# A reordered front, fills moved between the path rounds, and three differences for p's fill on GpSimd

## What was changed

Front: the coupling load is issued only after GpSimd has issued its second gather; the row index is computed in fewer VectorE operations; and the blends of the gathered rows are interleaved with the coarse march instead of following it.

Rounds: the seven `bridge` matmuls of each half, which added up the driven increments in PSUM, become seven GpSimd operations on a 16-bit tile `bridge` in SBUF and one matmul for each half. The reference point for the coupling sums is taken in round 1 instead of round 2, its matmuls are split (one chunk in round 1, three in round 2), and ScalarE copies them out after the last round. The drive part of the sweep's base is put into PSUM in round 0. `fill_p(1)` now stands directly behind `fill_p(0)`, in front of the fill of q. The conversion of the coupling to 16 bits goes from VectorE in rounds 1 and 2 to VectorE before and in round 0 (three chunks) and GpSimd (one chunk). `p_bump`, `p_part` and `p_low` of the last round are made by GpSimd instead of VectorE.

Sweep: one of the two `mean` operations of each half in the last stage is folded into a constant, and the two sums that begin `y` stand behind the second coarse correction instead of in front of it.

GpSimd still gives the second `consts_set` with the last instruction of its stream. The declarations of tiles and semaphores are left out below.

```diff
 K = T // L
 KB = K // NB
 ROUNDS_ON_PATH = 4
-REFERENCE = 2
+REFERENCE = 1
 MARCH = 2
 SPAN = T // MARCH
 PER_SPAN = K // MARCH
...
 
 POINT_SHARE = [scaled(r) for r in REACH[:3]]
 OWN_LIFT = scaled(1.0 + REACH[0])
+OWN_LAST = scaled(MEAN_SHARE + REACH[3])
 LAST = scaled((MEAN_SHARE * (OWN_LIFT - REACH[0] + 2.0 * BEGIN * POINT_SHARE[1] + 0.5 * BEGIN * POINT_SHARE[2]) - 1.0) / BEGIN)
 
 SHIFT = ALPHA / BETA
...
 P_REST = sum(a - b for a, b in zip(P_ON_Q, P_HALF))
 
 
-WARM_UP, WARM_CHANGE = 24, 8
+WARM_UP = 24
+ASKED_FIRST = 1
 
 
 SWEEP_BOUND = 8e-2
...
             for b, cs in sets:
                 sp.dma_start(x_t[:, cs], x[:, cs]).then_inc(x_loaded[b], 16)
             sp.dma_start(eye[:], identity).then_inc(eye_loaded, 16)
+            sp.wait_ge(gather_asked, 1)
             for b, cs in sets:
                 sp.dma_start(coup[:, cs], coupling[:, cs]).then_inc(coup_loaded[b], 16)
 
...
                     a.activation(by_half(less_sum), halves(of_drive), ACT.Copy, scale=-L * DT).then_inc(less_sum_ready, 1)
                 if r == REFERENCE:
                     a.activation(tanh_ref[:], pair[:, :, 1:], ACT.Tanh, scale=0.5).then_inc(tanh_ref_ready, 1)
-                    act.wait_ge(ref_summed, 1)
-                    a.activation(sums_ref[:], of_ref, ACT.Copy).then_inc(ref_ready, 1)
+            act.wait_ge(ref_summed, 1)
+            a.activation(sums_ref[:], of_ref, ACT.Copy).then_inc(ref_ready, 1)
 
             def take_p(h):
                 act.wait_ge(p_fill_ready, h + 1)
...
                     m = t.matmul(of_lean[:, c], lean_eye[j][:], drive_half[:, c, eighths(j)], start=c == j == 0, stop=c == NC - 1 and j == L - 1)
                 m.then_inc(cells_driven, 1)
 
-            def bridge(h, runs):
-                to = in_cells(filled[h], 0)
-                rows = in_cells(drive_half, h)
-                if runs[0] == 0:
-                    t.matmul(filled[h], nought[:], drive_half[:, :, steps(h)], start=True, stop=False)
-                for i in runs:
-                    t.matmul(to[:, :, :, i + 1:], step_eye[:], held(rows[:, :, :, i:i + 1], NC, KB, L - 1 - i), start=False, stop=False)
-
             def shares(to, steps_of, last):
                 cells = to.rearrange("p c (k j) -> p (c k) j", j=L)
                 rise = steps_of.rearrange("p c k -> p (c k)").unsqueeze(2).unsqueeze(3)
...
                         m = t.matmul(level[:, :, j:j + 1], bump_eye[j - 1][:], rise, start=False, stop=True)
                 m.then_inc(p_fill_ready, 1)
 
-            def base(h):
+            def base_of_drive(h):
                 t.matmul(sums[h], eye[:], drive[:, :, steps(h)], start=True, stop=False)
+
+            def base_of_reference(h):
                 t.matmul(in_cells(sums[h], 0), eye[:], held(sums_ref[:, :, h * KB:(h + 1) * KB].unsqueeze(3), NC, KB, L), start=False, stop=False)
+
+            def reference_sums(chunks):
+                for c in chunks:
+                    for j in range(NC):
+                        m = t.matmul(of_ref[:, c], coup[:, j, P * c:P * (c + 1)], tanh_ref[:, j], start=c == j == 0, stop=c == j == NC - 1)
+                return m
 
             pe.wait_ge(eye_loaded, 16)
             pe.wait_ge(lean_eyes_ready, 1)
...
                 t.matmul(into, p_eye[:], p_sum[:, :, 1:], start=False, stop=True).then_inc(sums_w_ready, 1)
                 if r == 0:
                     drive_of_cells(NC - 1)
+                    for h in range(NB):
+                        base_of_drive(h)
+                elif r == 1:
                     pe.wait_ge(fill_eyes_ready, 1)
-                    bridge(0, range(L - 1))
-                elif r == 1:
+                    pe.wait_ge(bridged, L - 1)
                     pe.wait_ge(less_sum_ready, 1)
-                    shares(filled[0], less_sum[:, 0], False)
-                    bridge(1, range(2))
-                elif r == 2:
-                    bridge(1, range(2, L - 1))
-                    shares(filled[1], less_sum[:, 1], False)
+                    for h in range(NB):
+                        t.matmul(filled[h], step_eye[:], bridge[:, :, steps(h)], start=True, stop=False)
+                        shares(filled[h], less_sum[:, h], False)
                     pe.wait_ge(tanh_ref_ready, 1)
                     for b in range(SETS):
                         pe.wait_ge(coup_loaded[b], 16)
                     pe.wait_ge(twice_lean_ready, 1)
-                    for c in range(NC):
-                        for j in range(NC):
-                            m = t.matmul(of_ref[:, c], coup[:, j, P * c:P * (c + 1)], tanh_ref[:, j], start=c == j == 0, stop=c == j == NC - 1)
-                    m.then_inc(ref_summed, 1)
+                    reference_sums(range(1))
+                elif r == 2:
+                    reference_sums(range(1, NC)).then_inc(ref_summed, 1)
                 else:
                     pe.wait_ge(p_low_ready, 1)
                     pe.wait_ge(p_part_ready, 1)
                     pe.wait_ge(p_bump_ready, 1)
-                    pe.wait_ge(sweep_eyes_ready, 1)
+                    pe.wait_ge(bump_eyes_ready, 1)
                     fill_p(0)
+                    pe.wait_ge(ref_ready, 1)
+                    fill_p(1)
             pe.wait_ge(q_part_ready, 1)
             for h in range(NB):
                 shares(filled[h], q_part[:, h], True).then_inc(fill_ready, 1)
-            pe.wait_ge(ref_ready, 1)
-            base(0)
-            fill_p(1)
-            base(1)
+            for h in range(NB):
+                base_of_reference(h)
+            pe.wait_ge(sweep_eyes_ready, 1)
 
             pe.wait_ge(consts_set, 2)
             with pe.While(keep_on(pe)):
...
                                 pe.wait_ge(point_half_ready[h], i)
                                 t.matmul(into, p_of_q[k - 1][i][:], point_half[i - 1][:, h], start=False, stop=False, skip_group_check=True)
                         if k == 0 and h == 0:
-                            pe.wait_ge(half_ready, NC * SETS)
+                            pe.wait_ge(half_ready, NC)
                         pe.wait_ge(shift_ready[h], k + 1)
                         for c in range(NC):
                             for j in range(NC):
...
 
                 for h in range(NB):
                     pe.wait_ge(q_end_ready[h], 1)
-                    base(h)
+                    base_of_drive(h)
+                    base_of_reference(h)
 
                 pe.wait_ge(p_miss_ready, NB)
                 for j in range(CELL):
...
             for j in range(PER_SPAN):
                 m = g.memset(ramp[:, j:j + 1], (2 * j + 1) / PER_SPAN)
             m.then_inc(ramped, 1)
-            g.memset(nought[:], 0.0)
+            in_cell = bridge[:].rearrange("p c (k j) -> p c k j", j=L)
+            g.memset(in_cell[:, :, :, 0], 0.0)
             g.memset(again[:], 1)
             g.memset(left[:], float(SWEEPS))
 
...
             for c in range(NC):
                 g.indirect_dma_start(out=near_rows[:, c], out_offset=None, in_=table,
                                      in_offset=bass.IndirectOffsetOnAxis(ap=row[:, c:c + 1], axis=0)).then_inc(gathered[c], 16)
+                if c == ASKED_FIRST:
+                    pool.sem_inc(gather_asked, 1)
 
             def scaled_eye(to, scale):
                 return g.tensor_scalar(to[:], eye[:], float(scale), None, ALU.mult)
...
                     g.memset(array[:, :, 0:1], 0.0)
             for j in range(1, L // 2 + 1):
                 scaled_eye(bump_eye[j - 1], -j * (L - j) / L / L)
-            scaled_eye(eye_half, 1.0)
+            scaled_eye(eye_half, 1.0).then_inc(bump_eyes_ready, 1)
+
+            pool.wait_ge(drive_half_ready, NC)
+            g.tensor_copy(in_cell[:, :, :, 1], drive_half[:, :, eighths(0)]).then_inc(bridged, 1)
+            for j in range(2, L):
+                pool.wait_ge(bridged, j - 1)
+                g.tensor_tensor(in_cell[:, :, :, j], in_cell[:, :, :, j - 1], drive_half[:, :, eighths(j - 1)], ALU.add).then_inc(bridged, 1)
+
             scaled_eye(minus_eye, -1.0)
-            scaled_eye(p_kept_eye, P_KEPT)
             for k in range(1, STAGES):
                 scaled_eye(begin_eye[k - 1], BEGIN if k == 1 else -0.5 * BEGIN if k == 2 else -1.5 * BEGIN)
                 scaled_eye(p_of_p[k - 1], P_STAGES[k - 1][0] - P_STAGES[k][0])
                 for i in range(k):
                     scaled_eye(p_of_q[k - 1][i], P_STAGES[k - 1][1 + i] - P_STAGES[k][1 + i])
+
+            last = ROUNDS_ON_PATH - 1
+            pool.wait_ge(path_made, last)
+            g.tensor_tensor(by_half(p_bump), halves(path[:, :, 1:]), halves(path[:, :, :K]), ALU.subtract).then_inc(p_bump_ready, 1)
+            pool.wait_ge(p_full_ready, 1)
+            g.tensor_tensor(by_half(p_part), halves(p_full[:, :, 1:]), halves(p_full[:, :, :K]), ALU.subtract).then_inc(p_part_ready, 1)
+            pool.wait_ge(p_sum_ready, last + 1)
+            g.tensor_tensor(p_low[:], p_full[:], p_sum[:], ALU.subtract).then_inc(p_low_ready, 1)
+
```

(127 more changed lines are left out.)

## The program it belongs to

```python
# x: (8, 256, 512), cond: (8, 512), coupling: (512, 512), bias: (512,)
ix = (cond + 1.0) * 0.5 * (L - 1)                 # L = 512; gather x at ix, linear between
x = x + ((1 - w1) * x[..., i0c] + w1 * x[..., i1c])
def derivative(q, p, drive):
    dq = q - q**3 / 3 - p + drive + tanh(q) @ coupling.T + bias
    dp = 0.08 * (q + 0.7 - 0.8 * p)
    return dq, dp
# 256 steps of RK4 with DT = 0.01 from q = p = cond, drive = x[:, t];
# q and p are clipped to +-20 after each step
out = x + q_trace
```

## Where the time went without the edit

| quantity | value |
| --- | --- |
| median of 3 runs | 86.64 us (86.64 to 87.84) |
| profiled execution, its own time | 86.86 us |
| span of the profile (core 7, the slowest) | 85.1 us |
| spans of the eight cores | 81.3 to 85.1 us |
| PE busy | 63.6 us (75%) |
| DVE busy | 56.9 us (67%) |
| ACT busy | 35.5 us (42%) |
| POOL busy | 26.1 us (31%) |
| granted TensorE clock, core 7 and core 6 | 0.827 and 0.894 |

### Its profile

How to read it: one execution, slowest core, us unless ns; L and a number is a source line. 1 busy time by engine, 2 the same in 40 slices (tenths; PEclk the granted TensorE clock), 3 DMA queues, 4 the chain that set the end, 5 groups by cost and what they waited for, 6 DMA issues and landing times. The chain is left out here.

```text
span 85.1 us, 1533 instructions; the slowest of 8 cores (81.3 to 85.1 us)
## 1 busy us (share of the span) xinstructions
PE 63.6 (75%) x522; PEld 42.6 (50%) x522; DVE 56.9 (67%) x151; ACT 35.5 (42%) x89; POOL 26.1 (31%) x81
## 2 busy tenths in 40 slices
PE   4999000899937987999989999997871999552930
PEld 4998000895626973654637466553441347330410
DVE  0707869806999918260068855999999999887350
ACT  6008949601606024050593996998700000920000
POOL 7378989989899940000000000000000000000000
PEclk9999965555999995559999999999999579985555
DMA  0489981000000000000000000000000000000033
GB/s 2 9 218 387 270 310 73 0 8 4 0 0 0 8 0 0 0 0 0 0 4 0 0 8 0 0 0 0 0 0 0 0 8 0 4 0 0 0 123 123
DMA packets 1480, 3.31 MB, mean 39 GB/s; under 512 B 320, under 2 KB 448, under 8 KB 1472
## 3 DMA queue, kind: packets, MB, share of 16 engines
q1 hardware_dynamic: 1152, 2.17, 8.9%
q0 software_dynamic: 320, 1.05, 3.8%
HBM read 2.69 MB, written 0.52 MB: 38 GB/s over the span
## 5 line engine op out<-in xcount | busy, mean ns | idle before, releaser
L601 PEld LDWEIGHTS bank<-shift,coup_half 128*128 128x128 f16 x128 | 7.4, 98 | 4.8 <-DVE shift L867 2.5
L601 PE MATMUL bank<-shift,coup_half 128*128 128x128 f16 x128 | 8.5, 219 | 1.0 <-DVE shift L867 0.4
L475 PE MATMUL bank<-ones 128*128 128x128 f32 x48 | 7.2, 322 | 1.2 <-POOL ones L670 1.2
L483 PE MATMUL bank<-drive_half,eighth_eye 128*128 128x32 f16 x32 | 2.6, 239 | 6.9 <-ACT drive_half L362 6.9
L475 PEld LDWEIGHTS bank<-ones 128*128 128x128 f32 x48 | 7.0, 236 | 1.2 <-POOL ones L670 1.2
L521 PE MATMUL bank<-drive,eye 128*128 128x512 f32 x8 | 5.8, 812 | 2.4 <-DVE q_end L724 2.4
L454 ACT ACTIVATE norm_tmp<-change 128x1024 f32<-128x1024 f32 x1 | 1.1, 1057 | 11.2 <-DVE change L927 11.2
L483 PEld LDWEIGHTS bank<-drive_half,eighth_eye 128*128 128x128 f16 x32 | 2.2, 127 | 7.0 <-issue 7.0
L522 PE MATMUL bank<-sums_ref,eye 128*128 128x512 f32 x8 | 5.0, 709 | 0.0
L422 ACT ACTIVATE tanh_q<-point 128x512 f32<-128x512 f32 x6 | 3.7, 622 | 2.4 <-DVE point L898 1.3
L683 POOL DMA_INDIRECT near_rows<-table,row x4 | 4.0, 1000 | 2.4 <-DVE row L736 1.6
(11 more groups left out here) (217 smaller groups left out, 167.5 us busy)
## 6 DMA issues: line engine op xcount, KB each, us to landing
coup<-coupling SPq DMA_DIRECT2D x2, 512.0 KB, 9.5
x_t<-x SPq DMA_DIRECT2D x2, 256.0 KB
out<-y SPq DMA_DIRECT2D x2, 256.0 KB, 2.0
eye<-identity SPq DMA_DIRECT2D x1, 64.0 KB
near_rows<-table,row POOLq DMA_INDIRECT x4, 7.6
small_t<-small SPq DMA_DIRECT2D x1, 4.0 KB, 1.7
```

Of the source, the lines that this page charges most:

```text
L475: t.matmul(unread, ones[:], ones[:], start=True, stop=True)
L483: t.matmul(of_drive[:, c], eighth_eye[:], drive_half[:, c, eighths(j)], start=c == j == 0, stop=c == NC - 1 and j == L - 1)
L601: m = t.matmul(into[:, c], coup_half[:, j, P * c:P * (c + 1)], shift[:, h, j], start=False, stop=c == j == NC - 1, skip_group_check=k > 0)
```

## Forecast, written ahead of the run

The prediction took GpSimd's last instruction to bound the sweep's start and TensorE's clock its first two stages: +0.4 (start) + 2.3 (clock) - 1.2 (`mean`) - 0.4 (`y`) = +1.1 us, so about 87.6 us, range 85.0 to 90.2.

## Timing with the edit

New time over old: 1.045, so slower.

The changed kernel takes 90.79 us (median of 4 runs, 90.60 to 91.23), against 86.64 us before. The ratio is 1.045, with a 95% interval of 1.033 to 1.057: slower by 4.15 us.

The account below looks back on a forecast made before the run.

Parts of the forecast that it names:

- the fills: Last writes of p and q before the sweep: forecast to end near 38 us, some 4 us earlier.
- the start of the sweep: Opening of the sweep by `tanh_q`: forecast at about 43 us instead of 42.62, held by GpSimd's last instruction.
- fourth `drive_half`: What GpSimd waits for after `eye_half`: forecast ready at about 16.3 us, against 16.95 before.
- bridge: Seven new bridge operations on GpSimd, estimated at 0.75 us each from `eye_half` plus a second input: 5.3 us.
- old work: What GpSimd already did before the change, from 13.7 to 30.7 us: 17.0 us, taken over unchanged.
- differences: The three differences added to GpSimd's stream (`p_bump`, `p_part`, `p_low`): 2.3 us.
- coupling: A quarter of the coupling, converted on GpSimd: 1.3 us.
- 0.8 for waits: Some waiting and interference with VectorE, taking GpSimd's end from 42.2 to about 43 us.
- The clock: TensorE idles ahead of the sweep; the first two stages run partly at half clock, about 2.3 us more.
- One `mean` less for each half: In the sweep, one mean operation per half leaves the chain: 2 x 0.61 = 1.2 us saved.
- `y` behind the second correction: In the sweep, about 0.4 of the 1.28 us of `y` comes off the chain.

## Afterwards

### Why the prediction was wrong

The measured 90.79 us lies above the range of 85.0 to 90.2 us around 87.6. The main cause of the slowdown is this: the second `consts_set`, for which TensorE and ScalarE wait ahead of the sweep loop, is given by the last instruction of GpSimd's stream, and the change made that stream end at 44.45 us instead of near 30.7. With that signal given early, the end of the stream waited for only later in the sweep, where its data are used, and all else left, the kernel took 83.9 us, 0.973 times the kernel before (0.964 to 0.982), where the changed kernel takes 1.045 times it. The rest of the change is together a gain, 83.9 against 86.86 us on the same chip, which this one wait turns into a loss of 4 us.

Point by point:

- The prediction said that GpSimd's stream would become the last thing the sweep waits for, in place of ScalarE's copy of p. That was right. The last copy of p ended at 39.71 us and q was written at 40.36 us, while `tanh_q` started at 45.85 us, with 6.14 us of wait that no data explains. It also said that the fills would end near 38 us, some 4 us earlier. They ended about 2 us later than that: p's last copy moved from 42.24 to 39.71 us, 2.5 us, and q came last. This had no part in the sum, since GpSimd was later still.
- The step that failed is the start of the sweep: about 43 us, or +0.4 us against before. It was 45.85 us, or +3.23 us, on the slowest core (+4.3 us in the mean of the eight cores). The sum for it was 16.3 (fourth `drive_half`) + 5.3 (bridge) + 17.0 (old work) + 2.3 (differences) + 1.3 (coupling) = 42.2 us, and 0.8 for waits. Measured were 19.48 + 6.10 + 15.44 + 1.43 + 2.00 = 44.45 us (each term to the start of the next), and 1.40 us for the handoff, from there to `tanh_q`.
- In that sum the mis-sized term that matters is the first. The prediction took the fourth `drive_half` to come earlier than before, at 16.3 instead of 16.95 us. It came at 19.48 us, 3.2 us later than forecast: 0.65 us is the gain that did not come, 1.41 us is the last blend, which ended at 17.90 instead of 16.49 us, and 1.12 us is the queue of ScalarE behind it. In that queue no `drive_half` is made ahead of the work on `pair`, and `pair` now stands on VectorE behind the first three blends. It ended at 16.98 us, against 11.43 us on the slowest core before, where ScalarE came to it only at 13.53 us. The lines, first before (core 7), then after (core 1):

```profile
10.94 0.49 DVE L780 SCALAR_TENSOR_TENSOR pair<-at,plain 128x64 f32<-128x64 f32 x2
12.19 0.49 DVE L724 SCALAR_TENSOR_TENSOR drive<-near_rows,lower,drive 128x256 f32<-128x256 f32 x1 [0.76 <-DMA near_rows<-table,row]
13.53 0.29 ACT L370 ACTIVATE tanh_pair<-pair 128x128 bf16<-128x128 f32 x1
...
13.36 0.49 DVE L750 SCALAR_TENSOR_TENSOR drive<-near_rows,lower,drive 128x256 f32<-128x256 f32 x1 [4.62 <-DMA near_rows<-table,row]
16.63 0.35 DVE L834 SCALAR_TENSOR_TENSOR pair<-at,plain 128x64 f32<-128x64 f32 x2
17.02 0.31 ACT L374 ACTIVATE tanh_pair<-pair 128x128 bf16<-128x128 f32 x1 [3.10 <-DVE pair L834]
```

- Of the later last blend, 1.17 us is the first gathered rows, which VectorE got later on this core (12.19 and 13.36 us). In the mean of the cores they came at 11.9 us before and 12.2 us after, so the wait for the gather did not get shorter, and the fourth `drive_half` moved from 16.7 to 18.4 us. With the old front put back it ended at 16.7 us again, the sweep started 1.2 us earlier, and the time fell to 89.33 us, ratio 1.032 (1.023 to 1.042).
- The other terms of the stream missed by less and partly cancelled: bridge +0.8, old work -1.6, differences -0.9, coupling +0.7 us. The handoff was another 0.6 us more than the 0.8 us allowed for all waits: before, the entry of the loop was hidden, and `tanh_q` followed ScalarE's last copy by 0.38 us; now it is in the open and takes 1.40 us on every core.
- The clock was right in kind and nearly in size: 2.3 us were forecast for the first two stages at the fallen clock. The first two stages took 12.11 us instead of 10.15 on the slowest core (+1.96), and with 21 matmuls that nobody reads in TensorE's gap they took 10.15 to 10.34 us on all cores, and the kernel 88.86 us, ratio 1.025. The granted clock was 0.50 from 45 us, after TensorE had been idle since 41.2 us, and 1.00 in 51 to 52 us. The Trainium skill, TensorE: Matmul & The Clock Gate, in the table of its Part 1, gives two levels, half for an idle engine and full for a busy one; the trace agrees with the two levels.
- The gains of the sweep came out near the forecast, as read from the traces; no run tested them alone. One `mean` less for each half: 1.2 us forecast, 1.00 from the second stage's last sums to `change`. `y` behind the second correction: 0.4 forecast, 0.35 from there to the end.
- The forecast added +1.1 us to 86.64 us, which is 87.7 and not 87.6 us; the slip changes nothing.
- Moving the last round's three differences to GpSimd, taken alone, is close to nothing. Back on VectorE the kernel takes 90.1 us, ratio 1.042 (1.035 to 1.050); the sweep starts 1.1 us earlier in the mean and 1.4 us on the slowest core, where 0.6 us of it is lost again at the lower clock.

What stays open: the bridge, the coupling chunk and the wait for `drive_half` were not each taken out of GpSimd's stream alone. The trace gives their lengths (6.10, 2.00 and 5.31 us), and they stand in one unbroken chain to the sweep.

### What to carry to other kernels

Before moving work to an idle engine, look for the signal that its last instruction gives, and who waits for it: an engine that is idle for more than half of the span may still hold the key to the next stage. Let each signal stand right behind the data it protects; here that alone turned 1.045 into 0.973. And when summing a stream that starts with a wait, follow the waited-for result back through the in-order queue of its engine: here an operation ahead of it (`pair`, for ScalarE) took 1.1 of the 3.2 us by which the start of the stream was missed, and the old front gave the sweep back 1.2 us.

### What the runs showed of the hardware

- GpSimd's cost per operation depends much on its form. A two-input operation of 128x128 on 16-bit tiles read and written with a stride of 8 elements took 0.78 us (median), and `p_bump`, `p_part` and `p_low` of nearly the same size, not strided and with at least one 32-bit input, took 0.43 to 0.55 us. The stride and the type differ together, so which of them costs is not shown.
- The clamp and conversion of a 128x512 chunk of the coupling, one input, took 1.92 us on GpSimd and 0.42 us on VectorE in the same kernel, 4.6 times less. The Trainium skill, GPSIMD Engine Reference, section 4.1 (Engine selection), puts GpSimd at about half of VectorE's speed for two inputs and close to full rate for one; for this one-input form the measurement differs, and it decides.
- The entry of the loop, from the end of what it waits for to the first `tanh_q`, took 1.40 us on each of the eight cores once nothing hid it.
- TensorE's gap of about 5 us ahead of the sweep, filled in part with matmuls that nobody reads, kept the clock on some cores and not on others. With 2.84 us of matmuls, the five cores with 2.1 to 2.5 us left idle fell to 0.50 during the first stage, and the three with 1.1 to 1.3 us left idle stayed at 1.00. With 4.85 us of matmuls and at most 0.63 us left idle, none fell and none lost more than 0.2 us.
